# A VectorE order of its own for the last FFN groups, with the second norm's modulation and FP4 scalings on VectorE instead of GpSimd

### What is the reference?

```python
def fp4_quant_dequant(x):                       # blocks of 16 along the last dimension
    scale = jnp.maximum(jnp.max(jnp.abs(xb), axis=-1, keepdims=True) / 6.0, 1e-12)
    idx = jnp.searchsorted(_MID, jnp.abs(xb / scale))
    return _GRID[idx] * jnp.sign(xn) * scale    # grid 0, 0.5, 1, 1.5, 2, 3, 4, 6

def ffn(x, w_gate, w_up, w_down):               # fp4_linear quantizes both operands
    gate, y = fp4_linear(x, w_gate), fp4_linear(x, w_up)
    return fp4_linear(silu(gate) * y, w_down)   # 256 -> 704 -> 256

mod = (silu(c) @ wmod).reshape(32, 6, 1, -1)
sa, ca, ga, sb, cb, gb = mod[:, 0], ..., mod[:, 5]
h = layernorm(x) * (1 + ca) + sa
x = x + ga * attention(h)                       # 16 heads of 16, bucketed relative bias
h = layernorm(x) * (1 + cb) + sb
x = x + gb * ffn(h)                             # x: (32, 512, 256) fp32
```

### What does the change do?

For n >= B VectorE leaves its slot loop and calls last_group once for a group, which has its operations in another order. The modulation (multiply, add) and the two scalings of the norm's output (by inv2, by scale2) leave GpSimd in these iterations and are in that order. ScalarE applies the norm behind the tanh of the second gate chunk, not ahead of it, and squares behind the copy of the second hidden transpose. GpSimd waits for the last scaling of the tile before, ahead of its first addition.

```diff
                     A(o[:, dt, :].rearrange("p (k q) -> p k q", k=2), src[:, :, dt, :], ACT.Identity,
                       scale=mod_col[:, dt:dt + 1], bias=mod_col[:, 2 + dt:3 + dt]).then_inc(a_act.sem, 1)
 
+            def normalize_2(it, s):
+
+                u, t = it.tile(s, 0), (s // 4 + 7) % NT
+                after(act, f1_pool, u, "shift")
+                if it.has_job(s - 1, "xqT"):
+                    wait(act, job_ready, it.job(s - 1, "xqT")[0] + 1)
+                A(ffn_in[:], x_mid[:, t, :], ACT.Identity, scale=rstd2[:], bias=shift2[:]).then_inc(f1_act.sem, 1)
+
+            def square_2(it, s):
+
+                after(act, f1_pool, it.tile(s, 0), "xn")
+                A(magic2[:], ffn_in[:], ACT.Square, scale=ROOT).then_inc(f1_act.sem, 1)
+
             def emit(whole):
                 it = whole
                 n, par = it.n, it.par
 ...
                             for t in range(2 * (s - 4), 2 * (s - 4) + 2):
                                 A(x_in[:, t, :], x_in[:, t, :], ACT.Identity, scale=rstd[:, t:t + 1],
                                   bias=shift[:, t:t + 1]).then_inc(a_act.sem, 1)
-                        if (r, j) == (1, 2) and it.has_tile(s, 0):
-                            u, t = it.tile(s, 0), (g + 7) % NT
-                            after(act, f1_pool, u, "shift")
-                            if it.has_job(s - 1, "xqT"):
-                                wait(act, job_ready, it.job(s - 1, "xqT")[0] + 1)
-                            A(ffn_in[:], x_mid[:, t, :], ACT.Identity, scale=rstd2[:], bias=shift2[:]).then_inc(f1_act.sem, 1)
-                        if (r, j) == (2, 3) and it.has_tile(s, 0):
-                            u = it.tile(s, 0)
-                            after(act, f1_pool, u, "xn")
-                            A(magic2[:], ffn_in[:], ACT.Square, scale=ROOT).then_inc(f1_act.sem, 1)
+                        if (r, j) == (1, 2) and it.has_tile(s, 0) and n < B:
+                            normalize_2(it, s)
+                        if (r, j) == (2, 3) and it.has_tile(s, 0) and n < B:
+                            square_2(it, s)
                         if (r, j) == (3, 3) and it.has_tile(s, 1):
                             u = it.tile(s, 1)
                             after(act, f2_pool, u, "xn")
 ...
                                 ps = read_job(it, s, kind)
                                 i = A(hq_h[:, 4:6, :].rearrange("p a q -> p (a q)"), ps[:, 0:2 * P],
                                       ACT.Copy).then_inc(f3_act.sem, 1)
+                        if (r, j) == (1, 3) and it.has_tile(s, 0) and n >= B:
+                            normalize_2(it, s)
+                        if (r, j) == (2, 3) and it.has_tile(s, 0) and n >= B:
+                            square_2(it, s)
 
             iterations(act, emit)
 
 ...
                     after(dve, f3_dve, u, "gb")
                     v.tensor_tensor(x_mid[:, s // 4, :], gated, x_mid[:, s // 4, :], ALU.add).then_inc(f3_dve.sem, 1)
 
+            def spread(ap):
+                return ap.unsqueeze(2).broadcast_to([P, D // BLK, BLK])
+
+            def modulate(it, s):
+
+                u, rp = it.tile(s, 0), (1 - it.par if s >= 4 else it.par)
+                after(dve, f1_act, u, "xh")
+                v.tensor_tensor(ffn_in[:], ffn_in[:], mod_rows[:, rp, 2, :], ALU.mult).then_inc(f1_pool.sem, 1)
+                after(dve, f1_pool, u, "mul")
+                v.tensor_tensor(ffn_in[:], ffn_in[:], mod_rows[:, rp, 3, :], ALU.add).then_inc(f1_pool.sem, 1)
+
+            def to_steps(it, s):
+
+                after(dve, f1_dve, it.tile(s, 0), "inv")
+                v.tensor_tensor(blocks(ffn_in[:]), blocks(ffn_in[:]), spread(inv2[:]), ALU.mult).then_inc(f1_pool.sem, 1)
+
+            def from_steps(it, s):
+
+                after(dve, f1_dve, it.tile(s, 0), "sub")
+                v.tensor_tensor(blocks(ffn_in[:]), blocks(ffn_in[:]), spread(scale2[:]), ALU.mult).then_inc(f1_pool.sem, 1)
+
+            def hidden_scales(it, s):
+
+                u = it.tile(s, 1)
+                after(dve, f2_dve, u, "h2")
+                after(dve, f3_pool, u - 1, "q")
+                block_scales(f2_dve, u, scale3[:], inv3[:], hidden[:, (s // 4) % 2, :])
+
+            def last_group(it, s):
+
+                out, attention = it.has_tile(s, 3), it.has_tile(s, 0)
+                gated_up, back = it.has_tile(s, 1), it.has_tile(s, 2)
+                if out:
+                    add_ffn(it, s, 0)
+                if attention:
+                    low_of(it, s, "ctxT", f1_act, f1_dve, it.tile(s, 0), ctx_h, ctx_l)
+                if gated_up:
+                    low_of(it, s, "xqT", f2_act, f2_dve, it.tile(s, 1), xq_h, xq_l)
+                if out:
+                    add_ffn(it, s, 1)
+                if attention:
+                    add_attention(it, s + 1)
+                    ln2_and_fp4(it, s + 1, (1, 1))
+                if gated_up:
+                    silu_times_up(it, s + 1, 0)
+                    silu_times_up(it, s + 1, 1)
+                if it.has_job(s + 1, "oT"):
+                    normalize_context(it, s + 1)
+                if attention:
+                    modulate(it, s)
+                if gated_up:
+                    silu_times_up(it, s + 2, 2)
+                if back:
+                    low_of_hidden(it, s + 2, 0)
+                if attention:
+                    ln2_and_fp4(it, s + 2, (2, 1))
+                if back:
+                    low_of_hidden(it, s + 3, 1)
+                if attention:
+                    to_steps(it, s)
+                if gated_up:
+                    hidden_scales(it, s)
+                if attention:
+                    ln2_and_fp4(it, s + 3, (3, 2))
+                    from_steps(it, s)
+
             def emit(whole):
                 for s in range(16):
                     it = whole.fresh(dve, s)
                     n, par = it.n, it.par
                     g, r = s // 4, s % 4
+                    if n >= B:
+                        if r == 0:
+                            last_group(it, s)
+                        continue
                     for j in range(4):
                         at = (r, j)
 
 ...
                             layer_norm_1(it, s, j)
                         if it.has_tile(s, 0):
                             ln2_and_fp4(it, s, at)
-                        if it.has_tile(s, 1):
-                            u = it.tile(s, 1)
-                            hid = hidden[:, g % 2, :]
-                            if at == (3, 0):
-                                after(dve, f2_dve, u, "h2")
-                                after(dve, f3_pool, u - 1, "q")
-                                block_scales(f2_dve, u, scale3[:], inv3[:], hid)
+                        if at == (3, 0) and it.has_tile(s, 1):
+                            hidden_scales(it, s)
 
                 if not whole.steady and whole.n == FIRST:
                     mod_and_bias_tables()
 ...
                                         ALU.subtract).then_inc(h_pool.sem, 1)
                     if r == 0:
                         if it.has_tile(s, 0):
+                            if n >= B:
+                                after(pool, f1_pool, u - 1, "q")
                             wait(pool, xres_loaded[t], 16 * ((n if s >= 4 else n - 1)))
                             wait(pool, rows_loaded[rp], 16 * (it.half(-1 if s >= 4 else -2) + 1))
                             q.tensor_tensor(x_mid[:, t, :], x_mid[:, t, :], mod_rows[:, rp, 1, :],
 ...
                             q.tensor_tensor(shift2[:], mean_var2[:, 0:1], neg_one[:, 0:1], ALU.mult).then_inc(f1_pool.sem, 1)
                             after(pool, f1_pool, u, "neg")
                             q.tensor_tensor(shift2[:], shift2[:], rstd2[:], ALU.mult).then_inc(f1_pool.sem, 1)
-                            after(pool, f1_act, u, "xh")
-                            q.tensor_tensor(ffn_in[:], ffn_in[:], mod_rows[:, rp, 2, :], ALU.mult).then_inc(f1_pool.sem, 1)
-                            after(pool, f1_pool, u, "mul")
-                            q.tensor_tensor(ffn_in[:], ffn_in[:], mod_rows[:, rp, 3, :], ALU.add).then_inc(f1_pool.sem, 1)
+                            if n < B:
+                                after(pool, f1_act, u, "xh")
+                                q.tensor_tensor(ffn_in[:], ffn_in[:], mod_rows[:, rp, 2, :], ALU.mult).then_inc(f1_pool.sem, 1)
+                                after(pool, f1_pool, u, "mul")
+                                q.tensor_tensor(ffn_in[:], ffn_in[:], mod_rows[:, rp, 3, :], ALU.add).then_inc(f1_pool.sem, 1)
                     if r == 2:
-                        if it.has_tile(s, 0):
+                        if it.has_tile(s, 0) and n < B:
                             after(pool, f1_dve, u, "inv")
                             q.tensor_tensor(blocks(ffn_in[:]), blocks(ffn_in[:]), spread(inv2[:], D // BLK),
```

(2 more changed lines are left out.)

### Where does the old version spend its time?

How to read it: one execution, slowest core, us unless ns; L and a number is a source line. 1 busy time by engine, 2 the same in 40 slices (tenths; PEclk the granted TensorE clock), 3 DMA queues, 4 the chain that set the end, 5 groups by cost and what they waited for, 6 DMA issues and landing times.

```text
span 3249.7 us, 67047 instructions
## 1 busy us (share of the span) xinstructions
PE 3103.0 (95%) x22916; PEld 1932.2 (59%) x22916; DVE 2745.2 (84%) x7909; ACT 2140.3 (66%) x3518; POOL 1816.2 (56%) x2169
## 2 busy tenths in 40 slices
PE   4899999999999999999999999999999999999985
PEld 2446666666666666666666666666666666666555
DVE  6778888888888888888888888888888888888865
ACT  4567666666666666666766666666666676676552
POOL 4525556555555555555655555556555555555455
PEclk7899999999999999999999999999999999999997
DMA  8344344244244333334424324424433433443200
GB/s 183 71 74 79 71 84 79 56 81 71 68 84 83 68 70 66 77 75 84 77 59 76 76 66 84 82 64 75 68 73 79 84 71 64 76 73 62 42 22 14
DMA packets 199937, 236.25 MB, mean 73 GB/s; under 512 B 25664, under 2 KB 178400, under 8 KB 199568
## 3 DMA queue, kind: packets, MB, share of 16 engines
q1 hardware_dynamic: 199600, 231.96, 36.2%
HBM read 162.74 MB, written 67.31 MB: 71 GB/s over the span
## 4 chain that ended last, share of the span: by engine, by line
PE 82%; ACT 6%; issue 5%; DVE 5%; POOL 1%; DMA 0%; DVEq 0%; POOLq 0%; ACTq 0%; SPq 0%
PE ps_x L702 33%; PE rings L673 14%; PE ps_o L691 13%; PE rings L656 13%; PE rings L659 5%; ACT probs L851 1%; PE ps_x L746 1%; ACT x_in L834 1%; DVE hq_l L1158 1%; DVE rings L1105 1%; ACT h_h L834 1%; ACT hq_h L966 1%; PE ps_x L767 1%; PE ps_x L752 1%; PE ps_x L759 1%
## 5 line engine op out<-in xcount | busy, mean ns | idle before, releaser
L1105 DVE CUSTOM_DVE_ANT_0 rings<-rings,band_z 128x512 f32<-128x512 f32 x2048 | 1403.1, 690 | 65.9 <-PE rings L673 59.2
L851 ACT ACTIVATE probs<-rings 128x1024 f32<-128x1024 f32 x1024 | 1050.1, 1025 | 532.9 <-PE rings L659 526.0
L673 PE MATMUL rings<-k_rows,q_half 120*128 120x512 bf16 x2048 | 792.2, 387 | 42.0 <-DVE row_max L1105 40.5
L656 PE MATMUL rings<-q_half,k_rows 121*128 121x512 bf16 x2048 | 701.9, 383 | 13.9 <-ACT probs L851 9.9
L659 PEld LDWEIGHTS rings<-rev,band_t 128*128 128x128 f16 x5632 | 409.3, 98 | 298.9
L691 PE MATMUL ps_o<-probs,values 128*32 128x512 f32 x4096 | 545.5, 605 | 0.0
L673 PEld LDWEIGHTS rings<-k_rows,q_half 120*128 120x128 bf16 x2048 | 196.7, 96 | 525.5 <-DVE row_max L1105 424.3
L659 PE MATMUL rings<-rev,band_t 128*128 128x64 f16 x5632 | 500.3, 192 | 0.0
L702 PE MATMUL ps_x<-w_gu_h,xq_h 128*128 128x512 f32 (+1 forms) x768 | 357.5, 465 | 1.1 <-DVE xq_l L1150 1.1
L1399 POOL TENSOR_TENSOR hidden<-hidden,inv 128x704 f32<-128x704 f32 x128 | 178.4, 1394 | 318.4 <-DVE inv L1144 318.4
L1204 DVE SCALAR_TENSOR_TENSOR tanh<-tanh,ps_x 128x256 f32<-128x256 f32 (+1 forms) x384 | 152.1, 396 | 172.3 <-ACT tanh L962 171.5
(11 more groups left out here) (187 smaller groups left out, 6723.5 us busy)
## 6 DMA issues: line engine op xcount, KB each, us to landing
parts_dram<-parts SPq DMA_DIRECT2D x128, 384.0 KB, 2.3
q_half<-parts_dram SPq DMA_DIRECT2D x384, 128.0 KB, 4.4
k_rows<-parts_dram SPq DMA_DIRECT2D x384, 128.0 KB, 7.1
mod_rows<-mod_rows_dram SPq DMA_DIRECT2D x32, 640.0 KB, 3.8
x_in<-in_x SPq DMA_DIRECT2D x32, 512.0 KB, 4.3
x_mid<-in_x SPq DMA_DIRECT2D x128, 128.0 KB, 2.0
out<-x_mid SPq DMA_DIRECT2D x128, 128.0 KB, 2.3
probs<-in_wmod SPq DMA_DIRECT2D x1, 1536.0 KB, 6.4
```

Source lines behind the costliest of these rows:

```text
L656: mm(ps_s[:, bank, :], kr[0:ROW_MAX + 1, h, k0:k0 + P], qr[0:ROW_MAX + 1, :], start=True, stop=False)
L673: mm(ps_m[:, bank, :], q_of(b, h)[0:ROW_MAX, j * P:(j + 1) * P], k_rows[par][0:ROW_MAX, h, :], start=True, stop=True).then_inc(mscores_rea ...
L851: A(prob_pair(s, j), ps_s, ACT.Exp).then_inc(exp_done, 1)
L1105: v.tensor_tensor_reduce(ps, ps, band_z[:, bias:bias + S], 1.0, LOWEST, ALU.add, ALU.max, row_max[:, par, 4 * h + j:4 * h + j + 1]).then_i ...
```

### What were the times without the change?

| | |
|---|---|
| median of three runs | 3253.53 us (3251.29 to 3253.67) |
| the profiled execution's own time | 3251.56 us |
| its span | 3249.7 us |
| granted TensorE clock, mean | 0.983 |
| PE busy | 3103.0 us (95%) |
| DVE busy | 2745.2 us (84%) |
| ACT busy | 2140.3 us (66%) |
| POOL busy | 1816.2 us (56%) |
| 3180 to 3200 us: PE, DVE, ACT, POOL busy | 10.77, 13.06, 5.77, 11.15 us of 20 |
| 3180 to 3200 us: granted clock | 0.79 |

### What was expected?

The prediction took a chain of waits across engines, none full, to bound the groups after the last score. Four groups saving 1.05 us and the first about 0.4 gave 4.6 of 3253.5 us: 3248.7 us, within 3245.8 to 3252.2.

### Faster or slower?

Change in run time: -0.16%.

| | before | after |
|---|---|---|
| median, lowest and highest of 12 runs each, us | 3253.10 (3250.38 to 3253.67) | 3245.73 (3242.63 to 3254.29) |
| profiled execution's own time, span, us | 3251.56, 3249.7 | 3249.03, 3247.2 |
| granted TensorE clock, mean | 0.983 | 0.984 |

The ratio is 0.9984, with a 95% interval of 0.9977 to 0.9991: faster by 0.16%, beyond the uncertainty. The difference of the medians is 7.4 us, more than the ratio says, since the runs of after spread over 11.7 us, three of them at 3253 to 3254 us. A range this wide is itself part of the result, and the profiled execution, 3.3 us above the median, is not one of the best. The three longest runs have a mean granted clock of 0.983, the four shortest of 0.985.

A forecast was written before the change was run, and what follows sets the result against it.

The forecast's parts named there:

- within 0.2% of before: Whole kernel's time: the case of a change within 0.2% either way, given a chance of 0.69.
- No engine is full in a group, and the chain decides: Loop after the last score: about 16.73 us per FFN group, set by waits hopping between engines, none of them full.
- Statistics ahead of the first silu product: Second norm's start: GpSimd's small operations end at about 6.05 us instead of 6.6, the norm's copy, 0.60 long, at 6.7.
- Eight terms of VectorE: Norm's copy to hidden's reduction: about 4.1 us, reduction at 10.8; 4.87 more to the next ctx_h at 15.7, saving 1.05.
- TensorE does not prevent it: Down product in a group: starts at about 10.5 us, needs 4.18, ends at 14.7, ahead of the next ctx_h.
- The first group saves 0.4: First of five groups, which also normalizes the last context on VectorE: saves about 0.4 us, the other four 1.05 each.
- The last two groups are not touched: End of the kernel: the last two groups have no attention tile, so nothing moves there.
- the late copy and the tanh behind it: Group before: second norm's input on ScalarE starts 6.67 us after ctx_h, the second chunk's gate tanh stands behind it.
- The way to a slower time: VectorE's moved operations held up by GpSimd, 1 us each for four: loop 19.7 us, kernel about 3267; over 0.2% slower: 0.07.

The follow-up runs named there:

- the filled kernel after: The whole change plus extra matmuls, results not read, in TensorE's idle times behind the last score; 3244.74 us, ratio 0.9978 to the kernel before.

### Why was the prediction right in its direction, and where its sum was off?

The main cause of the outcome: behind the last score a group (the work from one ctx_h copy to the next) is a chain that hops from engine to engine, and the new order of ScalarE's and VectorE's instructions shortens it from 16.73 to 14.98 us, while the move of work from GpSimd to VectorE lengthens it. Of these 1.75 us some 0.13 are the clock's: with the clock granted in full a group of the kernel before took 16.60 us. With the orders alone and the work left on GpSimd the group took 14.20 us and the kernel 3242.0 us; with the move alone 17.36 us and 3256.4 us; with both 14.98 us and 3245.7 us, against 16.73 us and 3252.2 to 3253.1 us of before. None of these groups has half the clock over the output projection or gate and up. In parts, per group: ScalarE's square of the norm's output placed behind its copy of hidden's second transpose, about 1.1 us (16.73 to about 15.6); the norm's copy behind the second tanh, 0.15 to 0.3 more (15.35); VectorE's order, about 1.15 more (14.20, by difference: this part was not run alone); the move, 0.78 back (14.98).

The forecast was 3248.7 us, within 3245.8 to 3252.2, most likely within 0.2% of before. The ratio, 0.16% faster, agrees with that, and taken from the 3253.53 us that the forecast started from it gives 3248.3 us. The median of 3245.73 lies 3.0 us below the forecast, 0.07 us under the range. (The forecast's own sum, 3253.53 less 4.6, is 3248.9.) Point by point:

- *No engine is full in a group, and the chain decides.* Right. GpSimd's busy time in the fourth group fell from 10.48 to 7.79 us and VectorE's rose from 10.84 to 12.51, with the group shorter by 1.75.
- *Statistics ahead of the first silu product bring the norm's copy to 6.1 us behind ctx_h, since GpSimd is busy with hidden until 4.74.* Right: 6.14 us; GpSimd's small operations began at 4.86.
- *Eight terms of VectorE make 4.1 us from the copy's end to hidden's reduction, and 4.87 us follow, 15.7 in all.* This is the term that was mis-sized: 3.52 us (6.74 to 10.26) and 4.72, so 14.98. The moved operations took the 0.42 us estimated. But the lengths add up to 3.84 us (the last chunk's products have 192 columns and take 0.35 us each), and operations that don't depend on the one before them start before it has ended by the profile: the norm's last small scale operation at 3194.64 takes 0.25 us, and the next instruction starts at 3194.81. That takes off another 0.3. The 0.15 is time that ctx_h had waited for TensorE before: the transposes that it reads stood behind the down product at half clock and ended 0.04 us ahead of it. The saving of a group was 1.71 to 1.76 us in three of the four groups for which 1.05 had been forecast; the fourth of them is the fifth group, below.
- *TensorE does not prevent it: the down product starts at about 10.5 us and needs 4.18.* Right: it started at 10.16 and took 2.4 us at full clock. That its output projection, gate and up could be the ones to run at half clock was not considered.
- *The first group saves 0.4.* It saved 1.13.
- *The last two groups are not touched.* No instruction moves in the groups without an attention tile (there are three), but their time is touched: in the profiled execution they took 29.85 us instead of 28.29, and the fifth group 17.21 instead of 16.77. This step failed. The granted clock was 0.67 there (0.74 before), and at the start of the fifth group about half, over gate and up. In the groups of the kernel before half clock fell on the down product, where there was slack; its last stretch, too, began at half clock (0.50 in its first 4 us, 0.52 after). The stretch took 26.90 us with the orders alone and 26.82 with the move alone, where these 4 us had the full clock, and with TensorE's idle times filled 26.82 after and 27.09 before. The spread of after fell from 11.7 to 2.7 us with the fillers.
- *What bounded the group before.* The forecast named the late copy and the tanh behind it, and left out the square, which waited for GpSimd and held ScalarE's next copy: it is worth about 1.1 us a group, as its new place alone (3248.1 us) shows, as much as VectorE's whole order. The sum had come out near the truth without it, since it had simply listed the new order.
- *The way to a slower time: the moved operations are held up while GpSimd runs.* It did not come: 0.41 to 0.43 us each. Three of the four run in 5.80 us in which GpSimd has nothing to do, the fourth behind its next operation. The mechanism is real in this kernel: the subtraction (L1205), which reads two SBUF operands, took 1.49 us, as before, and ended 0.29 us behind GpSimd's operation, while the addition just ahead of it, which has the same operands and started 0.16 us before GpSimd's operation, took 0.36. The Trainium skill's page "SBUF — State Buffer", section "SBUF: two separate sides", says that the port pair of the two engines is an exclusive lock and the loser fully blocks; the trace agrees with it, 1.49 us against 0.36.

Add the parts: 1.13 + 1.71 + 1.76 + 1.75 - 0.44 - 1.56 = 4.35 us in the profiled execution, near the forecast 4.6, by two errors of opposite sign: this closeness is luck. A fifth group at full clock would have given some 1.6 instead of -0.44 (15.15 us in the filled kernel after). The eight kernels, alike up to the last score, reached the first of these groups 3137.8 to 3140.0 us after the start, so the profiled spans alone (2.5 us apart) could not have told this.

Open: why the clock halves where it does. That it costs where it falls on output projection, gate and up was seen in groups of six kernels (0.50 to 0.66 in the first 4 us, 0.8 to 2.2 us longer); the three longest runs of after (3253 to 3254 us) had a lower mean clock than the four shortest (0.983 against 0.985), but where they lost it is not shown, as no trace of such a run was taken. Nor do fillers alone make a narrow spread: with the orders alone or the move alone the runs agreed within 2.6 and 2.3 us without them.

### What carries over to other kernels?

In a drain phase, where no engine is full, look in each engine's fixed order for an instruction that waits ahead of one that is ready: moving one such wait behind one copy gave 1.1 us a group here, while giving GpSimd's work to VectorE, which was on the chain, cost 0.8. Judge a reordering and a move of work apart, for a package of both can win only by the first: here the reordering alone was 3242.0 us, the package 3245.7. And compare such stretches group by group at equal granted clock, since two groups of the same kernel differed by 2.2 us by that alone.

### What did the runs show of the hardware that had not been expected?

- The place where the clock falls can be worth more than the change of a group. In the fifth group of after the six matmuls of the output projection and most of the twelve of the first two gate and up chunks were spaced 0.21 and 0.43 us apart instead of 0.12 and 0.23, and the group took 17.21 us against 14.98; the move alone had 19.04 against 17.36 and the square alone 17.34 against 15.6, each with a granted clock of 0.50 in the first 4 us behind ctx_h. Of the kernels without fillers the one with the orders alone lost least by it, 15.16 against 14.20, also at 0.50.
- Fillers (matmuls whose results nothing reads) of 2.3 us in the idle time ahead of the down product and of 0.9 us behind the transpose of the norm's output did not always keep the clock: 0.61 and 0.66 in the first 4 us of one group in each filled kernel, in the kernel after with no idle time of TensorE over 1.6 us in the group before. The runs of after agreed within 2.7 us with them, and they cost nothing measurable in the kernel before (ratio 0.9996).
- A VectorE operation with the same shape takes 0.42 us where GpSimd took 0.73 us for modulation and 0.62 for a scaling, yet the chain got longer with it. VectorE was on the chain, and GpSimd could do the modulation beside VectorE's last silu product.
